# Graph layer on one core: how the weights of a sort stage are set aside, sums beside the slots' one-hots, and a wider ring for gathered rows

## The diff under test

The copy that sets the weights of a sort stage aside becomes, in parts two to four and where the weights lie in SBUF, a `tensor_tensor` multiply with a column of ones that stays in PSUM bank 5. For that the sums of rows and shares move from banks 4 and 5 to banks 6 and 7. The comparison that makes a slot's one-hots also sums its row into a new small tile, `in_slots`, which nothing reads. KEPT goes from 20 to 4: 60 tiles instead of 44 are put by in DRAM in each of parts one and two, and the wide ring has 74 slots instead of 58.

```diff
--- before.py
+++ after.py
@@ -37,7 +37,7 @@
     KEY = 13
     QB = (NC * P).bit_length() - 1
     RING = 14
-    KEPT = 20
+    KEPT = 4
     STAGED_PARTS = 2
     WIDE = T - KEPT + RING
     SEEDS, OUTS = 3, 3
@@ -322,6 +322,7 @@
         last_col = sb("last_col", [T, 1])
         w_sum = sb("w_sum", [P, 2 * KD])
         eps = sb("eps", [P, 1])
+        in_slots = sb("in_slots", [P, T])
         x_sum = sb("x_sum", [P, T])
         x_sq = sb("x_sq", [P, T])
         x_neg = sb("x_neg", [P, T])
@@ -342,7 +343,8 @@
             return psum[:, i * D:(i + n) * D]
 
         LOW_BANK, KEY_BANK, WEIGHT_BANK = 4, 6, 7
-        ROW_BANK, SHARE_BANK = 4, 5
+        ROW_BANK, SHARE_BANK = 6, 7
+        ONE_BANK = 5
 
         def ranks(h):
 
@@ -356,6 +358,7 @@
         def turned_layer(l):
             return bank(5 + l % 2)[0:GH, 0:2 * G]
 
+        one_column = bank(ONE_BANK)[:, 0:1]
         turned_keys = bank(KEY_BANK)[:, 0:NC]
         turned_weights = bank(WEIGHT_BANK)[:, 0:NC]
         counted = bank(WEIGHT_BANK)[:, NC:NC + T + 1]
@@ -897,6 +900,7 @@
                 dve.wait_ge(s_v, steps[0])
 
             step(dve.memset(eps[:, :], EPS))
+            step(dve.memset(one_column, 1.0))
             dve.wait_ge(s_const, 2)
             dve.tensor_copy(part_f[:, 0:1], part_i[:, :])
             dve.tensor_scalar(part_f[:, 1:2], part_i[:, :], float(P), None, ALU.add)
@@ -979,7 +983,11 @@
                         if turns:
                             dve.wait_ge(s_turn_w[g], turns)
                         dve.wait_ge(s_sort[g], done)
-                        dve.tensor_copy(weights[1 - now], weights_now).then_inc(s_sort[g], 1)
+                        if g == 0 or weights_now is turned_weights:
+                            dve.tensor_copy(weights[1 - now], weights_now).then_inc(s_sort[g], 1)
+                        else:
+                            dve.tensor_tensor(weights[1 - now], weights_now, one_column.to_broadcast([P, NC]), ALU.mult
+                                              ).then_inc(s_sort[g], 1)
                         dve.wait_ge(s_sort[g], done + 1)
                         dve.tensor_tensor(to_low, low, high, ALU.min).then_inc(s_sort[g], 1)
                         done += 3
@@ -1161,7 +1169,8 @@
             def hot_of_tile(h, i, hots):
 
                 n = h * QT + i
-                return dve.tensor_scalar(hots[:, i, :], iota_n[:, 1:GS + 1], slot_of[:, n:n + 1], None, ALU.is_equal)
+                return dve.tensor_scalar(hots[:, i, :], iota_n[:, 1:GS + 1], slot_of[:, n:n + 1], 0.0, ALU.is_equal, ALU.add,
+                                         accum_out=in_slots[:, n:n + 1])
 
             def slot_hots(h):
```

## What the kernel has to compute

```python
def _L0_gnn_ref(x, weight, row, col, vals):
    h = jnp.einsum('nf,ef->ne', x, weight)
    msgs = vals[:, None] * h[col]
    return jax.ops.segment_sum(msgs, row, num_segments=8192)

x = x + _L0_gnn_ref(_layernorm(x), L0_gnn_weight, src, dst, edge_weight)
x = x + _L0_ffn_ref(_layernorm(x)[None], L0_ffn_W, L0_ffn_b)[0]
# _L0_ffn_ref: argmax of four groups of 16 columns and one more column feed 7 layers of
# 160 units (two positions matter); the rounded answers are added as one-hots, times 2,
# to columns 128 to 159 of the rows whose first two columns are at least 0.5
```

## The kernel as it stood

| stretch, us | what runs | PE busy | DVE busy | POOL busy (gathers) | DMA share | GB/s |
|---|---|---|---|---|---|---|
| 0 to 170 | first stage, sort of part one | 157.07 | 153.21 | 4.30 | 0.85 | 289 |
| 250 to 400 | walk of part one, sort of two | 148.07 | 105.04 | 111.05 (x99) | 0.73 | 222 |
| 400 to 550 | the same, and on | 144.85 | 112.96 | 116.48 (x111) | 0.92 | 303 |
| 550 to 700 | walk, sorts | 133.35 | 99.89 | 116.80 (x110) | 0.74 | 220 |
| 700 to 850 | walk, sorts | 133.83 | 97.85 | 116.17 (x112) | 0.89 | 288 |
| 1000 to 1150 | walk, last of the sorts | 130.99 | 100.36 | 117.10 (x109) | 0.79 | 238 |
| 1300 to 1450 | walk of part four, no sort | 140.63 | 53.92 | 113.57 (x120) | 0.73 | 210 |
| 1620 to 1680 | last layers | 44.05 | 33.48 | 2.83 | 0.46 | 138 |

### One profiled run, no edit

The page is one execution under the profiler, slowest core; times in us unless marked ns, Lnnn a source line. Parts: engine busy times, 40 slices in busy tenths (PEclk is TensorE's granted clock), DMA queues, the critical chain, the costliest instruction groups (busy, mean ns, idle before and its releaser), DMA issues.

```text
span 1680.2 us, 24194 instructions
## 1 busy us (share of the span) xinstructions
PE 1547.3 (92%) x3744; PEld 638.0 (38%) x3745; DVE 1097.0 (65%) x4158; ACT 549.2 (33%) x1193; POOL 1128.3 (67%) x1102
## 2 busy tenths in 40 slices
PE   7999999999998988888988988888999999999996
PEld 3444444444443333333333333333433333333442
DVE  8998866777768575666596666665433333337784
ACT  7777112222222222122122212222224444444332
POOL 0000756777777777777777777777777777777960
PEclk9999999999999999999999999999999999999988
DMA  9888886689998767888887777777877777776563
GB/s 319 276 285 291 272 285 179 191 259 308 312 312 279 221 188 212 289 281 291 287 282 249 202 213 238 237 232 240 263 214 211 209 210 210 210 208 198 177 205 103
DMA packets 171538, 405.40 MB, mean 241 GB/s; under 512 B 33666, under 2 KB 52386, under 8 KB 171170
## 3 DMA queue, kind: packets, MB, share of 16 engines
q0 software_dynamic: 81920, 268.50, 53.3%
q1 hardware_dynamic: 57794, 77.60, 13.7%
q10 hardware_dynamic: 31680, 57.69, 10.3%
HBM read 347.08 MB, written 63.96 MB: 245 GB/s over the span
## 4 chain that ended last, share of the span: by engine, by line
PE 72%; DVE 18%; issue 5%; DMA 2%; POOL 1%; ACT 0%; POOLq 0%; SPq 0%; DVEq 0%; ACTq 0%
PE psum L1481 52%; PE psum L1338 11%; DVE rows L1085 4%; PE psum L1513 4%; DVE rows L994 3%; DVE rows L982 2%; DVE rows L978 2%; DMA rows<-h_rows,rows 2%; DVE rows L984 2%; DVE rows L988 2%; POOL rows L662 1%; PE psum L1350 1%; PE psum L1354 1%; DVE rows L1006 0%; PE psum L1447 0%
## 5 line engine op out<-in xcount | busy, mean ns | idle before, releaser
L662 POOL DMA_INDIRECT rows<-h_rows,rows x1024 | 1070.7, 1046 | 489.6 <-issue 226.7
L1481 PE MATMUL psum<-rows 128*128 x2552 | 1182.5, 606 | 102.6 <-DVE rows L1085 47.9
L1481 PEld LDWEIGHTS psum<-rows 128*128 128x128 f32 x2552 | 452.6, 189 | 790.1 <-issue 780.1
L1085 DVE SCALAR_TENSOR_TENSOR rows<-row_q,rows 128x128 f32<-128x128 f32 x1276 | 431.9, 347 | 314.6 <-PE psum L1481 295.2
L1338 PE MATMUL psum<-rows 128*128 128x512 f32 x512 | 226.5, 598 | 0.8 <-ACT rows L721 0.8
L805 ACT ACTIVATE rows<-psum 128x512 f32<-128x512 f32 x104 | 62.1, 597 | 413.3 <-PE psum L1481 413.3
L994 DVE COPY_PREDICATED rows<-rows 128x256 f32<-128x256 int32 x392 | 171.4, 437 | 0.0
L803 ACT ACTIVATE rows<-psum 128x512 f32<-128x512 f32 x88 | 52.5, 597 | 339.4 <-PE psum L1481 339.4
L787 ACT ACTIVATE psum<-rows 128x512 f32<-128x512 f32 x256 | 153.7, 601 | 8.0
L1338 PEld LDWEIGHTS psum<-rows 128*128 128x128 f32 x512 | 96.4, 192 | 114.2 <-issue 114.0
L1006 DVE COPY rows<-psum 128x128 f32<-128x128 f32 x60 | 17.5, 292 | 171.4 <-PE psum L1350 171.3
(11 more groups left out here) (172 smaller groups left out, 602.2 us busy)
## 6 DMA issues: line engine op xcount, KB each, us to landing
summed_rows<-rows ACTq DMA_DIRECT2D x88, 256.0 KB, 5.5
rows<-summed_rows ACTq DMA_DIRECT2D x88, 256.0 KB, 4.2
rows<-in_x_blocks SPq DMA_DIRECT2D x32, 512.0 KB, 4.8
rows<-in_x SPq DMA_DIRECT2D x16, 1024.0 KB, 6.6
h_rows<-rows SPq DMA_DIRECT2D x64, 256.0 KB, 3.4
rows<-h_rows,rows POOLq DMA_INDIRECT x1024, 4.0
rows<-in_x ACTq DMA_DIRECT2D x44, 256.0 KB, 5.0
out<-rows SPq DMA_DIRECT2D x4, 2816.0 KB, 9.9
```

The lines of the kernel that those rows point to most:

```text
L662: pool.indirect_dma_start(into[:, (c + 1) % n_slots, :], None, h_dram, bass.IndirectOffsetOnAxis(ap=dst_i[g][:, i:i + 1], axis=0),).then_i ...
L1085: dve.scalar_tensor_tensor(spread[:, slot % SR, :], row_q[:, :], step_rows[g][:, i:i + 1], step_weights[g][:, i:i + 1].to_broadcast([P, P] ...
L1481: pe.matmul(banks[:, bass.ds(pe.snap(tile_wanted) % AGG, 1), :].rearrange("p t f -> p (t f)"), spread[:, slot % SR, :], landed_in[:, bass. ...
```

## Expected

Gathers were taken to bound the kernel from 260 to 1160 us. Faster gathers (75 us) and the ring (15), less 8 and 0 to 3 for sums, gave about 80 us off 1682: 1604 us, range 1576 to 1645.

## On the chip

The kernel now needs 1.1% less time.

The kernel now takes 1675.54 us, median of 10 runs, against 1697.81 us of 10 runs before. The ratio is 0.9891, with a 95% interval of 0.9856 to 0.9926: a little over 1% faster, where about 5% had been forecast. The profiled execution took 1672.55 us with a span of 1670.8 us, 9.4 us less than the span before.

What follows compares the result with a forecast made beforehand.

Steps and rivals of the forecast that it cites:

- the attribution: Gathers beside the sorts of parts two to four: SBUF-to-SBUF weight copies lengthen them; replacing these saves 0.115 us each, 75 us.
- The term for the ring: Before the walk, gather 50 waits 17.4 us for the first stage's last product; bound at gather 66, some 15 us go.
- The 8 us set against it: Loss from 17 MB more stored tiles on busy DMA engines and part three's narrow ring finding gathers left: 8 us together.
- The price of the longer stage: Sorts of parts two to four: 294 products at 0.41 instead of 0.298 us add 34 us to VectorE, mostly unseen.
- The term for the one-hots' sums: Beside the last layers, summing each one-hot's row costs 0 to 3 us.
- The strongest way to slower: Parts one and two: DMA engines saturate, seeds come late, VectorE's longer sort holds back spreads; ends at 1715 us.

## Looking back

### Why the prediction was wrong

**The main cause.** The change was expected to save 80 us, 75 of them because gathers beside the sorts would no longer be held up by the copy of the weights. They take 1.081 us after the change and took 1.077 us before. Each stage of the sort also has a predicated copy of the weights, most of them with all inputs in SBUF, and that holds a gather up too: put beside the last walk, where no sort runs, predicated copies made the mean gather 1.425 us (1.23 us without the longest one of 30), SBUF copies 1.223 us, products with a PSUM operand 0.953 us. With one of the two kinds left in the sort, the slow gathers remain, one a stage where the stages stand back to back. With the copy replaced by a product alone the kernel took 1.0006 times as long (interval 0.996 to 1.0052); with the predicated copy replaced as well (the weights are then not swapped, and only the walk can be compared), the gather fell to 0.992 us and the last one started at 1514 us, against 1571 us with products and predicated copies and 1568 us before. That is 54 us of the 75, and it needs both: with the predicated copy alone replaced, the gather took 1.054 us and the last one started at 1554 us.

**The step that failed.** It was the attribution. The forecast read that gathers with no SBUF-to-SBUF copy inside take 0.95 us and those with one mostly 1.37 to 1.57 us, put the difference down to the copy, and took 0.115 us off each of 653 gathers; the predicated copy does not stand in its sum. The copy and the predicated copy alternate within 1.67 us, so most long gathers had both inside: of 155 gathers over 1.25 us between 300 and 1160 us, 136 had one of each start while they ran. Sorted by what started in their first 0.95 us, 109 gathers with both took 1.330 us, 108 with the copy only 1.181 us, 72 with the predicated copy only 1.075 us. Even that count, made afterwards, makes the predicated copy look nearly harmless; once the copies are gone, 194 gathers with the same instruction inside took 1.309 us. The Trainium skill, in "SBUF — State Buffer", section "Who interferes with whom", says that copies and `tensor_scalar` can take a pair of SBUF ports that VectorE shares with GpSimd, and that a `tensor_tensor` was not seen to stall DMAs as a copy was. The 1.223 us of a gather beside added copies and the 1.001 us beside added two-input minima agree. The predicated copy cost the gathers of the sort the most here, 0.088 us each where it was the only copy left, against 0.062 us for the plain one.

The products did not leave the gathers wholly as they were. Between 300 and 1160 us 118 of 621 took over 1.25 us, where 155 of 624 had, but they took 1.498 us instead of 1.405. In the first part the gathers gained by it (1.022 us instead of 1.090 for gathers 100 to 255), in the second they lost (1.116 instead of 1.067 for gathers 256 to 511). Why the parts differ was not examined.

**The term for the ring** was nearly right. A wait of 17.4 us of the fiftieth gather, before the walk, was to shrink by 15 us. With the wider ring alone it is gone, the last gather starts 20 us sooner and the kernel is 1.5% faster (ratio 0.9853, interval 0.9774 to 0.9932; medians 20 us apart, where those of the whole change are 22 us apart). This is the whole of the measured gain. In the whole change GpSimd comes sooner to the sixty-sixth gather, which is now the one that has to wait for the last product of the first stage, and waits there for 7.3 us. The 8 us set against it for fuller DMA engines and a narrow ring that finds gathers left over did not come: with the ring alone the gathers took 1.073 us while 17 MB more of tiles were moved, and from the fiftieth gather on none waited over 1 us.

**The price of the longer stage** was forecast as mostly unseen, 34 us more on VectorE. It came to 33 us, 294 products at 0.411 us for copies at 0.298 us. Unseen it was only in the sum: the last gather started 3 us later where only the products were added (1571 for 1568 us), but the slow gathers, one a stage, grew with the stage from 1.37 to 1.49 us.

**The term for the one-hots' sums**, 0 to 3 us, missed a wait. In the profiled executions of the whole change and of the sums alone, a comparison of ten numbers on VectorE waited 11.43 and 13.56 us, while GpSimd ran 16 and 19 normalisations of 0.76 us on end, and TensorE then waited 11.4 and 13.0 us. The time behind the last gather grew from 112 to 120 and 122 us, and in the whole change that takes back about half of the 17 us by which its last gather starts sooner. The Trainium skill, in the same section of "SBUF — State Buffer", leaves the `tensor_scalar` that also writes out its accumulator out of those that can take the shared pair. The 0.43 us of each summing one-hot beside GpSimd agrees; plain ones took up to 0.84 us there. The Trainium skill also says there that whichever issues first holds the pair for one whole instruction. Here VectorE waited for sixteen; that it waited for these ports is argued, not shown. The times do not settle whether the sums cost more than 3 us (ratio 1.0009, interval 0.997 to 1.0048, sums alone). It may be that plain one-hots wait in the same way in some executions: in three other kernels without sums some took 12.5 to 19.7 us, and the kernel before spreads over 1677 to 1702 us, all but one run, where the one with sums stays within 1690 to 1698 us. No profile of one of the longer executions of the kernel before was taken, so this stays open.

**The strongest way to slower**, saturated DMA engines with late seeds and spreads, did not occur. The share of the DMA engines rose from 0.73 to 0.89 between 250 and 400 us and stayed at 0.92 between 400 and 550 us, and TensorE's wait for spreads was 45.2 us after and 47.9 us before.

### What to carry to other kernels

When gathers issued by GpSimd run beside a dense row of VectorE instructions, list every kind with all operands in SBUF, and time each beside the gathers alone before pricing the removal of one; kinds that alternate cannot be told apart by looking at which one lay inside a slow gather. Taking away one of two blockers can be worth nothing: here the slow gathers became fewer (118 for 155) and longer (1.498 for 1.405 us), in step with what was left. Sending rows ahead through a wider ring pays at once where the issuing engine had waited for a slot, and is worth what that wait was.

### What the hardware showed that was not expected

A predicated copy of 128x256 in SBUF makes the gathers that GpSimd issues beside it longer, as a plain copy does (means of 1.425 and 1.223 us, against 0.954 us without added instructions). A row of predicated copies and spreads kept one gather back for 7.16 us. In the other direction a 1x10 instruction of VectorE waited for 11.43 us beside GpSimd's back-to-back instructions with SBUF operands, and then ended while GpSimd's row still ran: neither side got its turn after one instruction of the other. What ends such a wait no run here shows. Where the sort's stages stood back to back, the slow gathers, about a quarter of all before and a fifth after, were mostly in step with them: their distance followed the stage from 1.67 to 1.80 us when the stage was made longer, though the product that had replaced the copy leaves a gather alone (0.953 us).
